# First expert stage in two token sets, its results stored by slot and gathered by row, and ScalarE moving finished slots

## The edit

The first expert stage takes groups 0 to 2 and groups 3 to 7 as two sets, each with regions, a table and slots of its own (31 and 47, so 78 slots). Its routed rows go to a tensor of their own without the result's row number. Its results are stored by SyncE in the order of the slots (`ys_first`), and GpSimd gathers them with eight indirect DMAs per group ahead of that group's combination; the row numbers for that (`rows_by_slot`) and the weights (`weigh`) are worked out by VectorE between slots. In both expert stages ScalarE moves the finished slot out of PSUM (`result`) in VectorE's stead. The second stage has 71 slots.

```diff
+
+def routed(cuts):
+    sets, first, base = [], 0, 0
+    for a, b in zip(cuts, cuts[1:]):
+        sets.append(Routed(range(a, b), first, base))
+        first, base = sets[-1].after, base + sets[-1].rows
+    return sets
+
...
-            def ffn(ph):
-
-                sp.wait_ge(tails_ready, ph + 1)
+            def zero_tails(j):
+
+                sp.wait_ge(tails_ready, j + 1)
+                ph = 0 if SETS[j] in PHASES[0] else 1
                 for e in range(E):
-                    r = row_at(row_regs[e], TAILI[0:1, e:e + 1], ROWS - P)
-                    sp.dma_start(xs[bass.ds(r, P), :], FILL[:, e, :]).then_inc(tails_zeroed, 16)
+                    r = row_at(row_regs[e], TAILI[0:1, j * E + e:j * E + e + 1], ROWS[ph] - P)
+                    to, zeros = (xs_first, FILL[:, e, 0:D]) if ph == 0 else (xs, FILL[:, e, :])
+                    sp.dma_start(to[bass.ds(r, P), :], zeros).then_inc(tails_zeroed, 16)
+
+            def first_ffn():
+
+                for j in range(len(PHASES[0])):
+                    zero_tails(j)
+                sp.wait_ge(xs_zeroed, 16 * (len(PHASES[0]) + 1))
+                sp.wait_ge(tails_zeroed, 16 * E * len(PHASES[0]))
+
+                def load(s):
+                    for j, part in enumerate(PHASES[0]):
+                        if s == part.first:
+                            sp.wait_ge(table_ready, j + 1)
+                            sp.wait_ge(scattered[j], rows_sent(j))
+                    need(sp, xt_done, s - XRING + 1)
+                    r = s % XRING
+                    row = row_at(row_regs[r], ROWI[0:1, s:s + 1], ROWS[0] - P)
+                    sp.dma_start(XS[:, r, 0:D], xs_first[bass.ds(row, P), :]).then_inc(xs_in[r], 16)
+
+                def store(s):
+                    r = s % XRING
+                    sp.wait_ge(yo_ready, s + 1)
+                    sp.dma_start(ys_first[s * P:(s + 1) * P, :], YO[:, r, :]).then_inc(ys_kept[r], 16)
+
+                for s in range(XRING):
+                    load(s)
+                for s in range(SLOTS[0]):
+                    store(s)
+                    if s + XRING < SLOTS[0]:
+                        load(s + XRING)
+
...
-            load_results(0)
             for i in range(-LEAD, T):
-                if (g := group(i, 8)) is not None and g + 1 < GROUPS:
-                    sp.wait_ge(yg_used, g + 1)
-                    load_results(g + 1)
                 if i % TS == 1 and seq(i // TS + 1):
                     middle_values(i // TS + 1)
-            ffn(1)
+            last_ffn()
...
-            def send_tile(place, i):
+            def send_tile(k, i):
+                place = k % GROUPS
                 for c in range(TOPK):
-                    pool.indirect_dma_start(xs, bass.IndirectOffsetOnAxis(ap=IDX[:, place, c, i:i + 1], axis=0),
-                                            XN[:, c, place, i, :], None).then_inc(scattered, 16)
-
-            def route(k, place):
+                    to, row = (xs_first, XN[:, 0, place, i, 0:D]) if k < GROUPS else (xs, XN[:, c, place, i, :])
+                    pool.indirect_dma_start(to, bass.IndirectOffsetOnAxis(ap=IDX[:, place, c, i:i + 1], axis=0),
+                                            row, None).then_inc(scattered[set_of(k)], 16)
+
+            def route(k):
 
                 start_route(k)
                 for i in range(TG):
-                    send_tile(place, i)
-
-            def results(ph):
-
-                with pool.Fori(0, SLOTS // XRING) as i:
+                    send_tile(k, i)
+
+            def gather(g, some):
+
+                need(pool, yg_used, g)
+                for n in some:
+                    i, c = divmod(n, TOPK)
+                    pool.indirect_dma_start(YG[:, c, i, :], None, ys_first,
+                                            bass.IndirectOffsetOnAxis(ap=YIX[:, g, c, i:i + 1], axis=0)).then_inc(yg_in, 16)
+
+            def results():
+
+                def send(i, r):
+                    pool.wait_ge(yo_ready, SLOTS[0] + i * XRING + r + 1)
+
+                    pool.sem_inc(tiles_sent, 1)
+                    pool.indirect_dma_start(ys, bass.IndirectOffsetOnAxis(ap=XS[:, r, D:D + 1].bitcast(U32), axis=0),
+                                            YO[:, r, :], None).then_inc(ys_out[r], 16)
+
+                with pool.Fori(0, SLOTS[1] // XRING) as i:
                     for r in range(XRING):
-                        pool.wait_ge(yo_ready, SLOTS * ph + i * XRING + r + 1)
-
-                        pool.sem_inc(tiles_sent, 1)
-                        pool.indirect_dma_start(ys, bass.IndirectOffsetOnAxis(ap=XS[:, r, D:D + 1].bitcast(U32), axis=0),
-                                                YO[:, r, :], None).then_inc(ys_out[r], 16)
+                        send(i, r)
+                for r in range(SLOTS[1] % XRING):
+                    send(SLOTS[1] // XRING, r)
...
             def attend(i):
                 if i % TS == 0 and seq(i // TS + 1):
                     mask_queries(i // TS + 1)
+                for part in range(3):
+                    if (g := group(i, 11 - part)) is not None and g > 0:
+                        gather(g, range(3 * part, min(3 * part + 3, TG * TOPK)))
                 if (g := group(i, 7)) is not None:
...
-            results(0)
+                        send_tile(GROUPS + g, part)
+
+            pool.wait_ge(yix_ready, 1)
+            for r in range(XRING):
+                pool.wait_ge(ys_kept[r], 16 * slots_before(1, r))
+            gather(0, range(TG * TOPK))
             for i in range(-LEAD, T + TAIL):
                 attend(i)
             exponentials(1)
-            results(1)
+            results()
...
 
                     pe.wait_ge(av_ready, b + s + 1)
-                    if isinstance(s, int) and s == SLOTS - 1:
-                        pe.wait_ge(yo_ready, b + s - 1)
+                    need(pe, yo_ready, b + s - 1)
 
...
 
-                def step(s, r):
-                    if not (isinstance(s, int) and s == SLOTS - 1):
+                def result(s, r, i):
+                    act.wait_ge(y_done, b + s + 1)
+                    need(act, (ys_kept, ys_out)[ph][r], 16 * i)
+                    act.copy(YO[:, r, :], YPS[r % 2]).then_inc(yo_ready, 1)
+
+                def step(s, r, i):
+                    if not (isinstance(s, int) and s == n - 1):
                         rows(s + 1, r + 1)
                     gelu(s, r)
-
+                    if not (isinstance(s, int) and s == 0):
+                        result(s - 1, (r - 1) % XRING, i if r else i - 1)
 
                 act.activation(TINY[:, :], BQ[:, :], ACT.Gelu_apprx_tanh).then_inc(act_step, 1)
                 rows(0, 0)
-                for s in range(RING):
-                    step(s, s)
-                with act.Fori(1, SLOTS // RING - 1) as i:
-                    for r in range(RING):
-                        step(i * RING + r, r)
...
+                for r in range(n % XRING):
+                    step(n // XRING * XRING + r, r, n // XRING)
+                result(n - 1, (n - 1) % XRING, (n - 1) // XRING)
...
+            def rows_by_slot():
+
+                for j, st in enumerate(PHASES[0]):
+                    of_set = slice(st.groups[0] * TG, (st.groups[-1] + 1) * TG)
+                    n = len(st.groups) * TG
+                    step(dve.tensor_tensor(FROM[:, :], END[:, j, :], NT[:, j, :], ALU.subtract))
+                    step(dve.tensor_scalar(FROM[:, :], FROM[:, :], float(st.first), float(P), ALU.add, ALU.mult))
+                    step(dve.tensor_tensor(FROM[:, :], FROM[:, :], REG0[:, j * E:(j + 1) * E], ALU.subtract))
+                    ohd = OHD[:, :, :].rearrange("p (c t) e -> p c t e", c=TOPK)
+                    for c in range(TOPK):
+                        step.later(dve.tensor_tensor(ohd[:, c, of_set, :], OH[:, c, of_set, :],
+                                                     FROM[:, :].unsqueeze(1).broadcast_to([P, n, E]), ALU.mult))
+                    step.wait()
+                step(dve.tensor_reduce(PK[:, :], OHD[:, :, :], AX_X, ALU.add))
+                for c in range(TOPK):
+                    step.later(dve.tensor_tensor(YIX[:, :, c, :], IDX[:, :, c, :],
+                                                 PK[:, c * T:(c + 1) * T].rearrange("p (g t) -> p g t", t=TG), ALU.add))
+                step.wait()
+                dve.sem_inc(yix_ready, 1)
+
...
-                    need(dve, ys_out[r], 16 * (i + SLOTS // XRING * ph))
-                    dve.tensor_copy(YO[:, r, :], YPS[r % 2]).then_inc(yo_ready, 1)
-
-                def ffn_round(i):
-
-                    for r in range(XRING):
+                def ffn_round(i, some=XRING):
+
+                    for r in range(some):
                         s = i * XRING + r
                         fixed = isinstance(s, int)
-                        if not (fixed and s + 1 >= SLOTS):
+                        if not (fixed and s + 1 >= n):
```

(142 more changed lines are left out.)

60 lines of the change are left out of this document (28 added, 32 removed).

## What the kernel has to compute

```python
x = x + 0.5 * ffn(layernorm(x))        # x is 16 x 256 x 128: 4,096 tokens of 128
x = x + attention(layernorm(x))        # 16 heads of 8, windows of 64 with the 64 before
x = x + 0.5 * ffn(layernorm(x))

def ffn(x):
    logits = (x * rsqrt(mean(x * x) + 1e-6) * d ** -0.5 * router_scale) @ router_w
    probs = softmax(logits)
    _, top_k_idx = top_k(logits, 2)    # 2 of 8 experts
    combine = one_hot weights of the two, renormalised, * per_expert_scale
    gate0, gate1 = einsum('bld,ehd->bleh', x, gating_w[:, 0 and 1])   # 8 x 256 x 128 each
    return einsum('bleh,ehd,ble->bld', gelu(gate0) * gate1, linear_w, combine)
```

## The kernel as it stood

| what | value |
|---|---|
| median of 3 runs | 772.62 us |
| the profiled execution's own time | 771.21 us |
| its span in the profile | 769.2 us |
| busy: PE, DVE, POOL, ACT | 516.9, 432.0, 375.8, 251.7 us |
| L514 gate matmuls | x1152, 162.5 us busy |
| L528 down matmuls | x576, 89.9 us busy |
| L503 transposes | x144, 42.9 us busy |
| L394 POOL scatter of results | x144, 964 ns each |
| L378 POOL scatter of routed rows | x128, 985 ns each |

### Profiler output for the unedited kernel

The page is one execution under the profiler, slowest core; times in us unless marked ns, Lnnn a source line. Parts: engine busy times, 40 slices in busy tenths (PEclk is TensorE's granted clock), DMA queues, the critical chain, the costliest instruction groups (busy, mean ns, idle before and its releaser), DMA issues.

```text
span 769.2 us, 20814 instructions
## 1 busy us (share of the span) xinstructions
PE 516.9 (67%) x7154; PEld 459.8 (60%) x7155; DVE 432.0 (56%) x1556; ACT 251.7 (33%) x580; POOL 375.8 (49%) x432
## 2 busy tenths in 40 slices
PE   1605013989989268898787879777772299998940
PEld 1505013879879247776666767666662288887930
DVE  6816161556656545767757585645346256665647
ACT  1101101333333125655444444444331033333313
POOL 8775656545545333232444454525156555545530
PEclk9999999999999659999899999999785599999975
DMA  9311111222222211101020201111101222222229
GB/s 286 122 54 37 49 58 52 77 73 79 79 68 73 77 42 43 51 23 44 23 61 26 64 26 33 30 30 30 29 26 47 63 63 80 77 70 72 76 86 277
DMA packets 62853, 51.43 MB, mean 67 GB/s; under 512 B 9152, under 2 KB 56000, under 8 KB 62656
## 3 DMA queue, kind: packets, MB, share of 16 engines
q1 hardware_dynamic: 54080, 32.56, 15.8%
q0 software_dynamic: 8704, 17.91, 7.1%
HBM read 24.61 MB, written 21.64 MB: 60 GB/s over the span
## 4 chain that ended last, share of the span: by engine, by line
PE 46%; DVE 20%; issue 15%; another core or an unknown queue 6%; POOL 4%; DMA 4%; SPq 3%; ACT 2%; DVEq 0%; POOLq 0%; ACTq 0%
PE PS L514 16%; PE PS L528 9%; DVE MB L1104 5%; PE PS L576 4%; DVE X L1076 3%; PE PS L582 3%; PE PS L503 2%; PE PS L572 2%; POOL xs_rows L378 2%; DVE BT L958 2%; PE PS L728 2%; POOL ys_rows L394 1%; PE PS L650 1%; PE PS L661 1%
## 5 line engine op out<-in xcount | busy, mean ns | idle before, releaser
L394 POOL DMA_INDIRECT ys_rows<-YO,XS x144 | 138.7, 964 | 125.4 <-issue 63.6
L514 PE MATMUL PS<-XST,WG 128*128 128x128 f32 x1152 | 162.5, 285 | 6.5 <-DVE WG L1031 5.6
L514 PEld LDWEIGHTS PS<-XST,WG 128*128 128x128 f32 x1152 | 143.6, 196 | 14.7 <-ACT XST L790 6.2
L378 POOL DMA_INDIRECT xs_rows<-XN,IDX x128 | 126.1, 985 | 52.9 <-issue 35.5
L1104 DVE TENSOR_REDUCE MB<-PS 128x8 f32<-128x1024 f32 x64 | 78.2, 1223 | 96.6 <-PE PS L572 74.8
L1022 DVE TENSOR_TENSOR AV<-PS,GA 128x256 f32<-128x256 f32 x144 | 61.0, 424 | 110.6 <-ACT GA L795 80.8
L576 PE MATMUL PS<-QM,K 32*128 32x128 f32 x1024 | 81.2, 300 | 31.0 <-DVE MB L1104 31.0
L528 PE MATMUL PS<-EXP,AV 128*128 x576 | 89.9, 279 | 11.2 <-DVE AV L1022 11.1
L795 ACT ACTIVATE GA<-PS 128x256 f32<-128x256 f32 x144 | 55.4, 384 | 111.5 <-PE PS L514 70.4
L576 PEld LDWEIGHTS PS<-QM,K 32*128 32x128 f32 x1024 | 68.7, 201 | 36.7 <-issue 34.8
L528 PEld LDWEIGHTS PS<-EXP,AV 128*128 128x128 f32 x576 | 76.4, 193 | 13.3 <-issue 13.2
(11 more groups left out here) (145 smaller groups left out, 827.9 us busy)
## 6 DMA issues: line engine op xcount, KB each, us to landing
XS<-xs_rows SPq DMA_DIRECT2D x144, 64.5 KB
YG<-ys_rows SPq DMA_DIRECT2D x16, 256.0 KB
VM<-VM SPq DMA_DIRECT2D x32, 128.0 KB, 2.4
XN<-ys_rows SPq DMA_DIRECT2D x16, 256.0 KB, 5.2
EXP<-experts SPq DMA_DIRECT2D x1, 3072.0 KB, 12.0
ys_rows<-YO,XS POOLq DMA_INDIRECT x144
X<-x SPq DMA_DIRECT2D x4, 512.0 KB, 6.4
xs_rows<-XN,IDX POOLq DMA_INDIRECT x128
```

The lines of the kernel that those rows point to most:

```text
L378: pool.indirect_dma_start(xs, bass.IndirectOffsetOnAxis(ap=IDX[:, place, c, i:i + 1], axis=0), XN[:, c, place, i, :], None).then_inc(scatt ...
L394: pool.indirect_dma_start(ys, bass.IndirectOffsetOnAxis(ap=XS[:, r, D:D + 1].bitcast(U32), axis=0), YO[:, r, :], None).then_inc(ys_out[r], 16)
L514: ins = pe.matmul(HPS[r % 2][:, c * P:(c + 1) * P], WG[r % 2][:, c * P:(c + 1) * P], XST[r % 2][:, :], start=True, stop=True)
```

## A guess before measuring

The prediction took both expert stages to be bound by TensorE and the ring of engines that feeds it. Its terms, -14 - 2 - 9 + 6 + 19 + 3, summed to +3 us, so 775 us, between 757 and 791.

## On the chip

The edit cost 10.7% of the run time.

The changed kernel takes 854.19 us, the median of 10 runs (849.52 to 857.22), beside 771.56 us for the kernel before in the same comparison: 1.107 times the time, with a 95% interval of 1.1045 to 1.1103. It is 83 us slower. The prediction was 775 us, between 757 and 791.

The account below looks back on a forecast made before the run.

Parts of the forecast that it names:

- Gathers in the attention: Inside the attention, gathers taking 10 us of GpSimd per group might cost another 3 us.
- The way into the attention: From the last first-stage result to the first masked queries: 39 us expected instead of 20, 19 us lost.
- Second stage: Second expert stage: a slot falls from 1.80 us to TensorE's 1.62, 71 slots instead of 72, saving about 14 us.
- the ring of engines: Both expert stages: TensorE and the engines feeding it bound a slot; the result copy on ScalarE shortens VectorE's part.
- First stage: First expert stage: 78 slots in 126 us save 2 us; VectorE's row numbers and weights between slots cost some 6.
- The start: First transpose at 118 us instead of 126.7, as only the first set's scatters gate it: 9 us saved.
- The faster end: Expert stages: a slot without the result copy nearer 1.5 us; 149 slots give another 18 us, about 758.

## Looking back

### Why the prediction was wrong

It summed six terms to +3 us and forecast 775, between 757 and 791, with slower the likeliest (0.45); the kernel took 854.2, 83 us more than before. The main cause is that the attention gets on slowly while GpSimd issues runs of indirect DMAs. The change put 64 of them, the gathers of first-stage results, in front of and into the attention, which takes 388 us instead of 335. With plain loads of the same size in their place, which leave out the sorting by token, it took 347 us and the kernel 799; with the indirect gathers kept and the sorting left out alike it took 389 and the kernel 852.

- **Gathers in the attention: +3 forecast, +53 measured. This is the step that failed.** The prediction charged GpSimd's time (10 us a group) and took nearly all of it for hidden. With GpSimd computing as long in the gathers' place the attention took 345 us, so its queue was indeed hidden. What the sum left out is what the DMAs do to the other engines: 41 us (388.2 less 347.3) for 45 gathers, on average 0.9 us of the attention for each, about the 0.96 us that GpSimd issues it. On the chip on which the plain loads ran, the attention with the gathers took 394.3 us, by which it is 47 us and 1.0 each. The 7 to 12 us by which the plain loads stay over the kernel before are not explained. Plain DMAs issued by GpSimd left the stretch at 351 us, so the indirect form is needed. The timeline shows TensorE at five matmuls in 0.7 us inside a run of gathers and at 64 in 1.1 us outside, and ScalarE beginning 4.1 us behind the last matmul that it waits for, where it was 0.6 us at a step without gathers. The kernel before shows such late starts behind its scatters of routed rows, so the sign was there to be read. By what means the engines are held is open: no run separates TensorE's operands, the supply of instructions and the signals from engine to engine. The granted clock over the attention fell from 0.86 to 0.81 with it; the runs do not separate that part. The Trainium skill, SBUF — State Buffer, section "SBUF: two separate sides", says that contention happens only at GpSimd's and VectorE's shared port or at the DMA ports, and that PE and ACT never wait on anyone. Taken as a rule for all that engines wait for, it would have the gathers leave TensorE alone; the measured 41 us decide against taking it so for indirect DMAs, and whether SBUF's ports have a part in them no run here shows.
- **The way into the attention: +19 forecast, +16.7 measured. Right.** A store, eight gathers of 1.26 us and their landing come before the first combination, and the second group's stand before scales and masks. With plain loads the way took 21 us, with GpSimd busy as long 29.
- **Second stage: -14 forecast, +3.2 measured.** The step was that VectorE's copy lies in the ring of engines that holds a slot at 1.80 us. Moving that copy alone, in the kernel before, made it 1.0113 times as slow (interval 1.0074 to 1.0151). Moved back in the changed kernel, the second stage fell from 133.4 to 126.6 us. What did shorten a slot was taking the scatters out, and with them the loads' wait for them: with plain stores 71 slots took 117.3 us, 1.65 each, ScalarE's copy kept. The 1.80 was a mean. From one slot's transpose to the next, the median is 1.62 us in the first stage of the kernel before, 1.64 in its second, and 1.63 in both stages after: half the slots ran at TensorE's 1.62 or below already. What lifts the mean is a few slots of 2.2 to 5 us (7 and 9 in the stages before, 10 in the second stage after, one in that stage with plain stores). The first of the two below, in the second stage after, took 3.24 us, the next 1.63:

```profile
707.32 0.27 PE L603 MATMUL PS<-CN,XS 128*128 128x128 f32 x1
...
710.56 0.33 PE L603 MATMUL PS<-CN,XS 128*128 128x128 f32 x1
...
712.19 0.27 PE L603 MATMUL PS<-CN,XS 128*128 128x128 f32 x1
```

- **First stage: -2 and +6 forecast, +5.7 measured. Nearly right, by another cause.** 78 slots took 134.7 us, 1.73 each instead of 1.79. VectorE's stops for row numbers (135.79 to 139.36) and weights (252.98 to 255.66) took 6.3 us, as forecast; without them a slot is 1.65. But the copy's engine hardly counts: back on VectorE the stage took 133.5. What this stage no longer has is GpSimd's scatters.
- **The start: -9 forecast, +0.9 measured.** The rows of the first set lay ready long before, as forecast, but the loads come behind the zeroing of the second set's tails (the unfilled rows behind each expert's last). In the timeline of the queue, before and after:

```profile
107.71 6.09 SPq L284 DMA_DIRECT2D xs_rows<-FILL  x8
```

```profile
108.60 16.24 SPq L331 DMA_DIRECT2D xs_first<-FILL  x8
...
125.71 6.07 SPq L348 DMA_DIRECT2D XS<-xs_first  x8
```

  Eight DMAs that took 6.1 us to issue took 16.2, up to 124.8, and the first load went out at 125.7. The first set's eight took 21.6 us as well, from 40.5 on. GpSimd's scatters run beside the eight in both kernels (to 123), so they alone do not explain it; why the DMAs took longer was not tried.

The faster end that the prediction named, a slot nearer to 1.5 us, did not come about: the best mean was 1.65.

### What to carry to other kernels

Price an indirect DMA on GpSimd not by GpSimd's time alone, but also by what the other engines do meanwhile: here 0.9 us of a stage dense in small matmuls for each, though GpSimd was off the critical path. Moving a scatter out of a stage of 128x128 matmuls (16 us for 71 of them, 0.2 each, with the loads' wait for them) and a gather into one of small matmuls carried the cost from where it showed less to where it showed most. An engine's waits without a releaser, lined up with another engine's run of DMAs, are the sign to look for, before the change is made, and one run with plain loads of the same size tells what such DMAs cost.

### What the runs showed of the hardware

- While GpSimd issued indirect DMAs in a run (0.96 us each, 0.30 apart), TensorE's small matmuls went from 64 in 1.1 us to five or six in 0.7 us, and ScalarE began 4.1 us behind the matmul it waited for, not 0.6 us as at a step outside the run. In the kernel before VectorE and ScalarE began 4.1 and 3.6 us behind theirs, after four scatters. The attention was the same for scattered rows and rows in order (388.2 and 388.6 us), and most of the excess over the 335 of the kernel before was gone with plain DMAs from GpSimd (350.7) and with computing on GpSimd (345.4).
- A plain DMA of 128 rows of 512 bytes held GpSimd for 557 ns, an indirect one for 965.
- Where GpSimd scatters, a copy of 0.27 us out of PSUM on ScalarE instead of 0.29 on VectorE, with TensorE's wait for it, made the kernel 7.8 us slower (779.9 against 772.1), though ScalarE was the least busy of the four engines (251.7 us).
- A slot's time was not spread evenly: from transpose to transpose, in the first stage of the kernel before, the median of 1.62 us stood beside a mean of 1.75, by 7 slots of 2.2 to 5 us.
